# High parts of weights and context on ScalarE, and new orders on three engines between two layers

## The edit

GpSimd no longer makes the high parts of the key weights (`WKH`) and of the first batch's turned context (`CTH`): ScalarE does, and GpSimd makes the low parts, those of the weights in two pieces. ScalarE makes the second square root after the first transpose and the first sine before the second. TensorE computes two products into a bank that nobody reads, ahead of the first turns (`transpose_tensor`); `second(3)` goes ahead of `first(6)` and `first(7)`, and `second(6)` and `second(7)` go behind the first scores. VectorE makes the second half of the normed rows ahead of the angles, and the last sum of the feed-forward part with its moments behind the first maximum.

```diff
@@ -544,11 +544,17 @@
             last.then_inc(s_oh2, 1)
             for t in range(2, NT):
                 mask_queries(t)
-            pool.wait_ge(s_wkl, 16)
-            pool.tensor_copy(WKH[:, :], wkraw[:, :]).then_inc(s_wk, 1)
-            pool.wait_ge(s_wk, 1)
-            pool.tensor_tensor(WKL[:, :], wkraw[:, :], WKH[:, :].bitcast(F32), ALU.subtract)\
-                .then_inc(s_wk, 1)
+            def low_weights(part):
+                cols = slice(PAIRS * P // 2 * part, PAIRS * P // 2 * (part + 1))
+                pool.wait_ge(s_wk, 1)
+                pool.tensor_tensor(WKL[:, cols], wkraw[:, cols], WKH[:, cols].bitcast(F32), ALU.subtract)\
+                    .then_inc(s_wk, 1)
+
+            def low_turned(c):
+                cols = slice(CH * c, CH * (c + 1))
+                pool.wait_ge(s_cth, c + 1)
+                pool.tensor_tensor(CTL[:, cols], RAW[:, cols], CTH[:, cols].bitcast(F32),
+                                   ALU.subtract).then_inc(s_ctl, 1)
 
             def split_queries(j):
                 pool.wait_ge(s_qe, j + 1)
@@ -573,8 +579,7 @@
             def split_turned(b, c):
 
                 pool.wait_ge(s_raw, 32 * b + 16)
-                if b:
-                    pool.wait_ge(s_k, NC * PAIRS * b - NC + c + 1)
+                pool.wait_ge(s_k, NC * PAIRS * b - NC + c + 1)
                 cols = slice(CH * c, CH * (c + 1))
                 pool.tensor_copy(CTH[:, cols], RAW[:, cols]).then_inc(s_cth, 1)
                 pool.wait_ge(s_cth, NC * b + c + 1)
@@ -591,8 +596,10 @@
                 pool.tensor_tensor(CNL[:, kt, :], raw, CNH[:, kt, :].bitcast(F32), ALU.subtract)\
                     .then_inc(s_cnl, 1)
 
+            for part in range(2):
+                low_weights(part)
             for c in range(NC):
-                split_turned(0, c)
+                low_turned(c)
             for c in range(NC):
                 split_keys(0, c)
             split_queries(0)
@@ -907,23 +914,33 @@
 
             def first_keys(c):
                 if c == 0:
-                    pe.wait_ge(s_wk, 2)
+                    pe.wait_ge(s_wk, 3)
                     pe.wait_ge(s_xnt, 4)
                 if c >= 2:
                     pe.wait_ge(s_ke, c - 1)
                 project_keys(0, c, 6 + c % 2)
 
             pe.wait_ge(s_ff, 16 * 7)
+            for _ in range(2):
+                pe.matmul(PS[:, 0, :], ident[:, :], W1[:, :], start=True, stop=True)
             transpose_tensor(pe, 0, 1, 6)
             first(0)
             first(1)
             transpose_tensor(pe, 1, 2, 7)
             first(2)
             first(3)
-            for n in range(FC0):
-                second(n)
-                first(FC0 + n)
-                first_keys(n)
+            second(0)
+            first(FC0)
+            first_keys(0)
+            second(1)
+            first(FC0 + 1)
+            first_keys(1)
+            second(2)
+            second(3)
+            first(FC0 + 2)
+            first_keys(2)
+            first(FC0 + 3)
+            first_keys(3)
             pe.wait_ge(s_ke, NC - 1)
             transpose_tensor(pe, 0, 3, 6)
 
@@ -944,6 +961,8 @@
 
                 m, w = UNITS * j + u, j % 2
                 h, qt = u // QT, u % QT
+                if m == 0:
+                    pe.wait_ge(s_q, 2 * FC0)
                 if u == 0:
                     pe.wait_ge(s_kl, NC * (j + 1))
                     pe.wait_ge(s_kx[w], 64 * (j // 2 + 1))
@@ -1011,8 +1030,8 @@
             pe.wait_ge(s_xnt, 5)
             pe.wait_ge(s_wst, 16 * 6)
             project_queries(0)
-            for n in range(FC0, 2 * FC0):
-                second(n)
+            second(FC0)
+            second(FC0 + 1)
 
             def next_keys(j, c):
                 if c == 0:
@@ -1041,6 +1060,9 @@
                 for name in PE_ORDER:
                     if name in work:
                         work[name]()
+                        if i == -2 and name == "s0":
+                            second(FC0 + 2)
+                            second(FC0 + 3)
                         if i == -1 and name in ("k0", "k1", "k2"):
                             [lambda: values_weights(0), lambda: values_weights(1), values_bias][int(name[1])]()
                         if i == -1 and name == "s3":
@@ -1195,10 +1217,10 @@
             all_blocks(a, nothing, nothing, block, turned)
 
 
-            ln_scalar(a, 1)
-            ln_scalar(a, 2)
-            a.wait_ge(s_th, 2)
-            a.activation(trig[:, 4:6, :], trig[:, 2:4, :], ACT.Sin).then_inc(s_ths, 1)
+            def high_turned(c):
+                cols = slice(CH * c, CH * (c + 1))
+                a.wait_ge(s_raw, 16)
+                a.activation(CTH[:, cols], RAW[:, cols], ACT.Copy).then_inc(s_cth, 1)
 
             def store_turns(n):
                 f = n % FC0
@@ -1241,18 +1263,27 @@
                 a.wait_ge(s_lnv, k - 2)
                 a.activation(rstd[:, cols], rstd[:, cols], ACT.Exp, scale=-0.5).then_inc(s_std, 1)
 
+            ln_scalar(a, 1)
+            a.wait_ge(s_wkl, 16)
+            a.activation(WKH[:, :], wkraw[:, :], ACT.Copy).then_inc(s_wk, 1)
             transpose_scalar(a, 1, 0, 6)
+            ln_scalar(a, 2)
             a.wait_ge(s_th, 4)
+            a.activation(trig[:, 4:6, :], trig[:, 2:4, :], ACT.Sin).then_inc(s_ths, 1)
             store_turns(0)
+            high_turned(0)
             store_turns(1)
+            sines(0)
+            high_turned(1)
             transpose_scalar(a, 1, 1, 7)
-            sines(0)
             store_turns(2)
             sines(1)
             relus(0)
+            high_turned(2)
             store_turns(3)
             sines(2)
             relus(1)
+            high_turned(3)
             store_turns(4)
             sines(3)
             relus(2)
@@ -1272,6 +1303,7 @@
             ln_log(3)
             store_keys(0, 3, 7)
             relus(4)
+            relus(5)
             a.activation(bq8[:, :], bco[:, 0, :], ACT.Copy, scale=SCALE1).then_inc(s_bq, 1)
             transpose_scalar(a, 2, 0, 6)
             a.wait_ge(s_bq, 1)
@@ -1307,9 +1339,8 @@
                 a.activation(OS[:, :], PS[:, 6, :], ACT.Copy).then_inc(s_os, 1)
 
             store_queries(0)
-            for n in range(FC0 + 1, 2 * FC0):
-                relus(n)
-            ln_log(4)
+            relus(6)
+            relus(7)
 
             def step(i):
                 work = {}
@@ -1329,6 +1360,8 @@
                         if i == -1 and name in ("k0", "k1"):
                             for n in range(2):
                                 store_values_weights(2 * int(name[1]) + n)
+                        if i == -1 and name == "e0":
+                            ln_log(4)
                         if i == -1 and name == "e3":
                             transpose_scalar(a, 2, 1, 6)
 
@@ -1700,8 +1733,9 @@
                 v.scalar_tensor_tensor(r, w, 1.5, r, ALU.add, ALU.mult).then_inc(s_rstd, 1)
 
             ln_moments(v, 1, X)
+            ln_apply(v, 1, X, XN)
             ln_moments(v, 2, X)
-            ln_apply(v, 1, X, XN)
+            ln_apply(v, 2, X, XN)
             v.wait_ge(s_ths, 1)
             chain(v.tensor_tensor(trig[:, 0, :], trig[:, 5, :], fcol[:, 2, :], ALU.mult))
             chain(v.tensor_tensor(trig[:, 7, :], trig[:, 4, :], fcol[:, 3, :], ALU.mult))
@@ -1709,29 +1743,27 @@
             chain(v.tensor_tensor(trig[:, 0, :], trig[:, 0, :], fcol[:, 3, :], ALU.mult))
             chain(v.tensor_scalar(trig[:, 6, :], trig[:, 0, :], 0.1, None, ALU.mult))
             angles(0)
-            ln_apply(v, 2, X, XN)
+            bias_x(0)
             angles(1)
             add_sines(0)
-            bias_x(0)
             angles(2)
             add_sines(1)
             angles(3)
             add_sines(2)
             angles(4)
             add_sines(3)
-            bias_x(1)
             angles(5)
             angles(6)
             add_first(0)
             angles(7)
             ln_moments(v, 3, X)
             add_sines(4)
+            add_sines(5)
             ln_refine(3)
             ln_normed(v, 3, X, XN)
-            for n in range(FC0 + 1, 2 * FC0):
-                add_sines(n)
-            add_first(1)
-            ln_moments(v, 4, X)
+            add_sines(6)
+            add_sines(7)
+            bias_x(1)
 
             def out_bias():
                 v.wait_ge(s_row, 16 * 3)
@@ -1805,6 +1837,9 @@
                 for name in DVE_ORDER:
                     if name in work:
                         work[name]()
+                        if i == -2 and name == "m0":
+                            add_first(1)
+                            ln_moments(v, 4, X)
                         if i == -1 and name == "m1":
                             ln_refine(4)
                             ln_normed(v, 4, X, XN)
```

## What the kernel has to compute

```python
x = x + tanh(g_xattn[0]) * L0_xattn(layernorm(x), ctx, idx, ...)   # 16 heads, gathered keys
x = x + tanh(g_ffn[0]) * L0_ffn(layernorm(x), ...)
x = x + tanh(g_xattn[1]) * L1_xattn(layernorm(x), ctx, ctx, ...)   # 16 heads of 64, all 1601 keys
x = x + tanh(g_ffn[1]) * L1_ffn(layernorm(x), ...)

def L0_ffn(x, W1, b1, theta, w_real, w_imag, W2, b2):              # 128 -> 512 -> 128
    hidden = x @ W1 + b1
    imag = w_imag * sin(theta + hidden * 0.1)
    phase = cos(theta) * w_real + sin(theta) * w_imag
    return relu(hidden + phase * imag * 0.1) @ W2 + b2

def L1_xattn(query, key, value, ...):
    q, k, v = query @ Wq + bq, key @ Wk + bk, value @ Wv + bv      # 16 heads x 64
    out = softmax(q @ k.T / 8) @ v
    return layernorm(out @ Wo + bo + query) * gamma + beta
```

## The kernel as it stood

| | before |
|---|---|
| median of 3 runs | 1044.71 us (1041.41 to 1045.97) |
| profiled execution | 1040.8 us, span 1039.0 us |
| PE busy | 961.8 us (93%) |
| DVE busy | 747.5 us (72%) |
| ACT busy | 712.2 us (69%) |
| POOL busy | 375.8 us (36%) |
| PE busy from 160 to 220 us | 35.05 of 60 us |

### Its profile

The page is one execution under the profiler, slowest core; times in us unless marked ns, Lnnn a source line. Parts: engine busy times, 40 slices in busy tenths (PEclk is TensorE's granted clock), DMA queues, the critical chain, the costliest instruction groups (busy, mean ns, idle before and its releaser), DMA issues.

```text
span 1039.0 us, 19116 instructions
## 1 busy us (share of the span) xinstructions
PE 961.8 (93%) x6613; PEld 777.7 (75%) x6613; DVE 747.5 (72%) x1651; ACT 712.2 (69%) x1546; POOL 375.8 (36%) x509
## 2 busy tenths in 40 slices
PE   4698884589999999999999999999999999999977
PEld 2566662367888888888888888888888888888754
DVE  4867777846777777777777777777777777677774
ACT  3488795656767777777776777777767777777642
POOL 7952113252332252633324353322253633333000
PEclk9699998789999999999999999999999999999998
DMA  5000003221121112112221122121112111211000
GB/s 142 1 2 2 2 2 116 63 49 49 43 74 49 48 43 76 43 43 74 49 53 43 45 79 53 43 80 48 43 44 75 43 43 45 57 43 43 17 1 21
DMA packets 32899, 49.02 MB, mean 47 GB/s; under 512 B 5920, under 2 KB 26656, under 8 KB 32800
## 3 DMA queue, kind: packets, MB, share of 16 engines
q1 hardware_dynamic: 32800, 47.77, 17.4%
HBM read 12.49 MB, written 0.52 MB: 13 GB/s over the span
## 4 chain that ended last, share of the span: by engine, by line
PE 74%; DVE 4%; issue 1%; ACT 1%; DVEq 0%; ACTq 0%
PE PS L978 19%; PE PS L961 11%; PE PS L990 10%; PE PS L998 9%; PE PS L991 9%; PE PS L963 4%; PE PS L1007 3%; PE PS L903 2%; PE PS L905 2%; PE PS L904 2%; PE PS L940 1%; DVE negpart L1759 1%; DVE PL L1771 1%; ACT PU L1291 1%; PE PS L1063 1%
## 5 line engine op out<-in xcount | busy, mean ns | idle before, releaser
L1771 DVE TENSOR_TENSOR PL<-PS,PH 123x512 fp32r<-123x512 f32 (+1 forms) x416 | 283.9, 690 | 187.9 <-ACT PH L1301 184.7
L1301 ACT ACTIVATE PH<-PS 123x512 fp32r<-123x512 f32 (+1 forms) x416 | 246.2, 601 | 212.4 <-PE PS L978 212.4
L978 PEld LDWEIGHTS PS<-ident,PU 128*123 128x123 f32 (+1 forms) x1664 | 236.3, 185 | 53.8 <-issue 23.7
L978 PE MATMUL PS<-ident,PU 128*123 128x128 f32 (+1 forms) x1664 | 260.5, 278 | 2.4 <-ACT PU L1291 1.1
L1759 DVE TENSOR_REDUCE negpart<-PS 128x1 f32<-128x804 f32 x256 | 242.0, 987 | 6.7 <-PE PS L963 5.2
L1291 ACT ACTIVATE PU<-PS,negmax 128x804 f32<-128x804 f32 (+1 forms) x256 | 235.1, 928 | 10.6 <-DVE negmax L1762 10.6
L998 PE MATMUL PS<-PL,CNH 123*128 123x512 f32 (+1 forms) x416 | 192.2, 462 | 0.0
L568 POOL CAST KN<-K 128x402 fp32r<-128x402 f32 x128 | 67.2, 525 | 305.8 <-ACT K L1234 305.6
L961 PE MATMUL PS<-KN,QN 64*128 64x402 f32 x768 | 175.8, 361 | 1.4 <-ACT PU L1291 0.8
L963 PE MATMUL PS<-KX,QX 64*128 64x402 f32 x768 | 175.1, 360 | 0.0
L990 PE MATMUL PS<-PH,CNH 123*128 123x512 f32 (+1 forms) x416 | 169.7, 408 | 0.3 <-ACT OS L1307 0.3
(11 more groups left out here) (173 smaller groups left out, 1227.3 us busy)
## 6 DMA issues: line engine op xcount, KB each, us to landing
KX<-KN SPq DMA_DIRECT2D x128, 201.0 KB, 3.1
QX<-QN SPq DMA_DIRECT2D x64, 128.0 KB, 2.3
RAW<-in_ctxN SPq DMA_DIRECT2D x4, 832.0 KB, 4.6
RAW<-in_ctxT SPq DMA_DIRECT2D x4, 804.0 KB, 4.6
AT<-in_keys SPq DMA_DIRECT2D x2, 256.0 KB, 3.7
X<-in_x SPq DMA_DIRECT2D x1, 512.0 KB, 5.0
W<-in_w SPq DMA_DIRECT2D x2, 256.0 KB, 4.1
wkraw<-in_wk SPq DMA_DIRECT2D x1, 512.0 KB, 4.2
```

Source lines behind the costliest of these rows:

```text
L978: last = pe.transpose(PS[0:m, 4 + n % 2, u * P:(u + 1) * P], PU[:, i % 2, u, kt * TK:kt * TK + m], ident[:, :])
L1301: a.activation(PH[0:m, n % 2, :], PS[0:m, 4 + n % 2, :], ACT.Copy).then_inc(s_ph, 1)
L1771: v.tensor_tensor(PL[0:m, n % 2, :], PS[0:m, 4 + n % 2, :], PH[0:m, n % 2, :].bitcast(F32), ALU.subtract).then_inc(s_pl, 1)
```

## Measured

The kernel needs nearly the same time, 0.33% less.

| | before | after |
|---|---|---|
| median, 13 runs each | 1043.19 us (1041.41 to 1045.97) | 1039.95 us (1037.88 to 1041.13) |
| ratio after / before | | 0.9967, 95% interval 0.9956 to 0.9977 |
| span of the profiled execution | 1039.0 us | 1039.3 us |

What follows compares the result with a forecast made beforehand. Between layers no engine is full: one chain through the first feed-forward part and attention preparation sets the time, then TensorE fills the loop. Sum -4.0 + 1.0 + 0.7 - 1.9 = -4.2 us; predicted 1040.5 us, range 1036 to 1044.5.

Steps and rivals of the forecast that it cites:

- The sum: Whole kernel: -4.0 + 1.0 + 0.7 - 1.9 = -4.2 us, to 1040.5 us.
- the first term: Up to the first sum with sines in the feed-forward part: new order brings it from 185.41 to near 181.4 us, 4.0 us gained.
- one loss: ScalarE's high parts: two of four context pieces, 0.5 us each, fall where ScalarE is nearly full, 1.0 us lost.
- the late part: Before the first attention scores: half of the second products moved behind them, scores start about 1.9 us earlier, little more kept.
- the first stretch: From the normed rows to the first sum with sines: earlier second half, unblocked first half and earlier sine gain 4.0 us.
- a clock that rises earlier: TensorE's two unread products fill an idle engine; nothing was booked for the clock rising earlier.
- a cost of 1.0 us on a full ScalarE: Two of four context copies, 0.5 us each, fall where ScalarE is nearly full: 1.0 us lost.
- The second product moved ahead of two first products: Half 0 of the feed-forward part: this move on TensorE delays the last angles, 0.7 us lost.
- Booking nothing for these products: TensorE's two unread products only fill an idle engine; no gain counted for an earlier clock rise.
- the shift reaches the end nearly whole: Loop from 260 us, TensorE busy 764.79 of 779 us: it can't hide a changed start, so earlier gains arrive almost whole.

## Review

### Why the prediction was right in its sum and wrong in its reasons

The main cause: GpSimd no longer works while VectorE prepares the normed rows and the small trigonometric factors. (Before the change only the rows held others up; in the new order the factors stand right ahead of the first angles.) Of the 3.4 us that the change gained (ratio 0.9967, 0.9956 to 0.9977), moving the high parts to ScalarE alone, with no order changed, gained 2.2 us (0.9979, 0.9971 to 0.9988). With the high parts back on GpSimd and all new orders kept, only 0.8 us of gain was left, which can't be told from none (0.9992, 0.9983 to 1.0001). And with them on GpSimd but started behind VectorE's first angles the gain was whole again, within the interval (0.9969, 0.9959 to 0.9979). VectorE's second half of the normed rows took 2.68 us before the change, 1.15 us after, 2.90 us with the high parts back on GpSimd, and 1.11 us with them there but later.

Point by point; times count from the last sum of layer 0's attention.

- The sum was forecast at -4.2 us, to 1040.5 us; measured were -3.4 us by the ratio, and 1039.95 us. That it came so close is in part luck, as the next points show: the first term had another cause, one loss came from the clock and not from the copies, and the gain of the late part was booked too large.
- The step that failed is the reason given for the first stretch, the 4.0 us up to the first sum with sines. The size was right: that sum moved from 18.71 to 14.77 us. But the prediction gave all of it to the new order: the second half of the normed rows ahead of the angles, the first half not waiting for the second's moments, the first sine ahead of the second transpose. With just that order undone the sum still came at 16.42 us and the kernel still gained 3.8 us (0.9964, 0.9950 to 0.9978); with all new orders kept and the high parts back on GpSimd it came at 18.34 us. The prediction saw that the normed rows were "slowed to 2.68 us", and didn't ask by what. GpSimd's rows in the same timeline answer it: its work on the context runs beside these rows, and VectorE's 128x4 operation from 173.55 to 175.81 us ended with GpSimd's subtraction, which ran from 173.45 to 175.80 us. The Trainium skill's page "SBUF — State Buffer", section "Who interferes with whom", has the rule: the two engines lock a shared pair of ports for a whole instruction.
- The order does help in the traces, but the clock took much of it back. TensorE's first second product (`second(0)`) stood at 21.14 us before, at 19.39 us with the high parts on ScalarE and the old orders, at 19.89 us with the new orders and the high parts on GpSimd, and at 16.52 us after the change. But with the new order TensorE ran dry ahead of it, for 3.64 us after the change and 4.29 us with the high parts on GpSimd (0.84 us before). Its granted clock then fell to the lower level, and from the first to the third second product (`second(2)`) it took 6.34 and 6.36 us instead of 4.71 us. So the third stood at 22.86 us after the change (24.10 us with the old orders), and with the high parts on GpSimd at 26.25 us (25.85 us before). The prediction booked nothing for a clock that rises earlier, and did not reckon with one that falls at this place: 1.6 us in this trace.
- The copies were booked as a cost of 1.0 us on a full ScalarE. From the first sum with sines to the third second product it takes 7.14 us before, and also with the high parts moved alone and with the early order undone, so the copies that fall there cost nothing. After the change it takes 8.09 us, about the loss that was booked; but with the copies back on GpSimd, at the same lower clock, it is 7.91 us, and with the copies on ScalarE at the higher clock (late part put back) 6.47 us, so the loss is that of the clock. The sign of this term was wrong: the part of the change that was forecast to cost is the one that gained.
- The second product moved ahead of two first products was sized at 0.7 us lost. From the third second product to the low parts of the first queries it is 17.23 us in both kernels with the old order of TensorE and 18.17 to 18.20 us in the six with the new one, so this stretch lost 1.0 us. The other small moves in that stretch are in the six as well, and weren't tried apart.
- The late part was sized at 1.9 us. From the queries' low parts to the second maximum the kernels with the late part moved take 10.18 to 10.20 us and those without 11.08 to 11.21 us: 0.9 to 1.0 us. The first maximum did come 4.5 us earlier, but the product of the value weights, ahead of the second scores, waits 0.84 us for the moved sum, since it writes the bank that the sum reads. The time of the kernel doesn't show this gain: with the late part put back it was 0.9958 (0.9945 to 0.9970) of before. In its trace that kernel kept the higher clock at the first second products and reached the queries 0.83 us sooner, which covers most of the loss; whether its other executions did isn't known.
- The first half of the normed rows is done 1.8 us earlier (4.98 instead of 6.75 us), but nothing comes of it: the two unread products start at 4.14 us, take 3.48 us, and hold the first turns until 7.45 us (before 6.89 us). The turns then run at the higher level of the clock, 0.60 instead of 1.08 us, and ScalarE has the result at 8.09 us instead of 8.02. Booking nothing for these products was right up to there in this trace; the kernel without them wasn't tried.
- That the shift reaches the end nearly whole held in these two traces: the second maximum is 3.0 us earlier, and the end of the span 3.5 us. In all eight traces the way from the second maximum to the end takes 817.5 to 819.7 us, a spread as large as most terms of the sum.

What stays open: whether filling TensorE's idle gap gives the 1.6 us back in most executions. After the change TensorE stood idle for 3.64 us and then ran a first product in 1.92 us instead of 1.02 us, in a stretch whose granted clock was 0.66 as a mean of its two levels, 1.2 and 2.4 GHz. With three unread products in that gap the clock stayed at 1.00 and the kernel came to 0.9949 (0.9936 to 0.9963) of before. But with the late part put back and the gap left unfilled, it came out at 2.26 us in the profiled execution and the clock stayed at 1.00 too, and the intervals of the filled kernel and of the change overlap.

### What to carry to other kernels

When a VectorE operation is much longer than its equals, read GpSimd's rows at the same microseconds before crediting an order or an engine: here a 128x4 operation took 2.26 us beside GpSimd and 0.16 us without it, and half of the normed rows 2.68 us and 1.15 us. When an engine is made to finish sooner, look at what it does next: here TensorE ran dry for 3.64 us, its clock fell, and 1.6 us were lost again. Work on GpSimd that nobody needs soon can be held back by one wait until VectorE has passed its critical part; that gave as much as moving half of it to ScalarE. And gains that are smaller than the spread of the runs are best read between shared events of the traces, where the same stretch repeated to 0.03 us in six kernels.

### What the runs showed of the hardware that was not expected

- ScalarE makes an fp32r copy about as fast as GpSimd: 1.06 against 1.04 us for 128x1024, 0.53 against 0.52 us for 128x402. What differs is whom it disturbs.
- GpSimd is slowed too: after the change its first two subtractions of 128x402 took 1.26 and 1.40 us, beside VectorE's angles, and the two later ones 1.04 us each.
- TensorE's clock in the same units differed between executions of programs that are equal up to there: 0.66 from 187 to 190 us after the change, 1.00 with the late part back. It fell behind the three longest idle stretches ahead of the first second product (3.64, 4.29 and 4.51 us) and stayed up behind the shorter ones (0.81 to 2.26 us). A single profile shows where it fell once.
